# A new order of work on all five engines, and 16 matmuls that nothing reads

## The chip, the cores and the metric

One core of one Trainium2 chip runs one program: five engines, each working through its own list of instructions in order, with semaphores between them. The metric is the device time of one execution in microseconds. Before the change three runs took 555.11, 556.52 and 561.5 us, with a median of 556.52 us. The profiled execution took 555.37 us; its span, from the first to the last recorded instruction, is 553.4 us.

## What is computed

Four sequences of 1024 tokens with 256 channels pass through a token mixer and a feed-forward part, each with a layer norm ahead and behind and a residual. Cut to what matters:

```
xn   = layernorm(x)
q,k  = silu(conv4(xn Wq^T)), silu(conv4(xn Wk^T))     # 4 heads of 64
v    = silu(conv4(xn Wv^T));  beta = sigmoid(xn Wb^T)
q,k  = q/|q|, k/|k|
delta: per chunk  T = inverse of a unit lower-triangular matrix of k k^T beta
                  u = T (beta v) - T (beta k) S;  o = q S + mask(q k^T) u
                  S = S + k^T u                        # carried from chunk to chunk
fir  = causal filters of length 3, 15 and 63 over v, per channel
p    = softmax(gates(xn)/temp), clipped and shifted    # 5 weights per head
o    = p0 fir3 + p1 fir15 + p2 fir63 + p3 delta + p4 v
x    = x + layernorm(rmsnorm(o) Wo^T)
x    = x + layernorm(sigmoid(xr Wr^T) * (relu(xk Wk2^T)^2 Wv2^T))   # xr, xk mix a token with the one before
```

Everything is float32.

## The kernel before, in words

The program runs in three stages that overlap at their borders.

**First stage.** For each of the 4 sequences (index b) and each quarter of 256 tokens (index q): VectorE takes the row statistics (`a_row_stats`), GpSimd the powers and most normed rows (`a_power`, `a_norm`; the first rows are VectorE's `a_first`), TensorE transposes the normed rows (`a_xT`, L1431) and multiplies them by Wv (`a_proj`, L1442), ScalarE and VectorE do the four-tap convolution (`a_tap` L702, `a_conv` L1045) and the silu (L709), TensorE turns the values again (`a_win`, L1454, transposes), and ScalarE copies them out twice (`a_win_out` L714, `a_vb` L723). The gates' matmuls and their softmax lie in between (`a_gate` L1465, `gates_shifted`, `gates_exponent`, `gates_mixed`). `fir_gates` (L1514) ends the stage on TensorE. The first transposes need the identity matrix, which lies in the tile `cst` and comes with the DMA of L285.

**Filters.** 64 filter tiles of four matmuls each (`fir_tile`, L1497), gated on VectorE (L1106), summed on GpSimd (L516, L518) and turned on TensorE (L1506). From the 32nd tile on, the q and k projections of the first chunks are mixed in.

**Chunks.** 16 chunks of 64 tokens (index n or m). A chunk's projections (`proj`, L1558) come up to 8 chunks ahead of its use. SyncE issues every DMA of the program, in one list: `window_in(m)` (L336) fetches the normed tokens of chunk m for `proj(m)`; `gram_store` (L373) puts k's products into DRAM; `block_in` (L386) and `diag_in` (L398) bring them back as blocks and diagonals; GpSimd inverts the blocks of 4 chunks at a time (`solve_begin`, 15 `solve_column`s); `solved_store` (L390) stores the inverse and `solved_in(n)` (L436, 4 DMAs) and `products_in(n)` (L414 and L419, 6 DMAs) bring what `low_first(n)` (L1610 on TensorE) needs; `values_in` (L344), `direct_in` (L352) and `rows_in` (L360) bring values and input rows, `rows_out` (L365) stores the result. Then TensorE does `low_first`, `low_second`, `off_first`, `off_second`, `scan_kq`, `scan_u`, `scan_so`, `o_turn` (L1694), `y_rows`, `x_turn`, `ffn_k` (L1738), `ffn_r`, `ffn_v`, with VectorE, ScalarE and GpSimd between every two of them.

**What sets the order.** Nothing is scheduled by the hardware or a compiler: each engine's block ends in a long written-out list of calls such as `proj(9, 0, 1); scan_u(1); ...`, and each call begins with its semaphore waits, so a call whose input is late holds all that stands behind it on its engine. A `block_in` waits until the blocks before it are solved, a `window_in(m)` waits until all four projections of chunk m-2 are done, `solved_in` waits for `solved_store` to land.

## Time and profile before

| | us |
|---|---|
| median of 3 runs (lowest, highest) | 556.52 (555.11, 561.5) |
| profiled execution | 555.37 |
| its span | 553.4 |
| TensorE busy in the span | 493.1 (89%) |
| TensorE weight loads | 393.6 (71%) |
| VectorE busy | 386.7 (70%) |
| ScalarE busy | 338.0 (61%) |
| GpSimd busy | 330.3 (60%) |

Busy times are those of the records; the ends of matmuls are modelled and a matmul at the lower clock counts as longer, so a busy TensorE is not TensorE at its best. Each float32 matmul stands in the trace as two instructions, each transpose as one. The granted clock of TensorE is told as a share of 2.4 GHz: 1.00 is 2.4 and 0.50 is 1.2 GHz. Its mean over this execution is 0.973. SyncE shows up as SPq, the time in which it issues DMAs.

### The profile page before, as it was taken

What the parts mean: (1) busy time and instruction counts of PE and PEld (TensorE: products, weight loads), DVE (VectorE), ACT (ScalarE), POOL (GpSimd) and SP (SyncE); (2) the same over time, 40 slices, a digit from 0 to 9 for tenths busy, and PEclk for the clock granted to TensorE, in tenths of its full rate; (3) what the DMA queues carried; (4) which work ended last, traced back from release to release, by engine and by line L of the source; (5) the groups of instructions that cost most, each with busy time, mean ns of one, the idle gap of its engine ahead of it and who ended that gap; (6) DMA issues with size and microseconds to landing.
All of it is one profiled execution on the core that took longest, in us unless ns stands there. A gap on an engine that the chain in (4) does not pass through costs nothing.

```text
span 553.4 us, 23792 instructions
## 1 busy us (share of the span) xinstructions
PE 493.1 (89%) x9588; PEld 393.6 (71%) x9588; DVE 386.7 (70%) x1001; ACT 338.0 (61%) x965; POOL 330.3 (60%) x411
## 2 busy tenths in 40 slices
PE   0799969999999889789899999999979899999974
PEld 0677747667777667677787878887757778878763
DVE  4599994558678874773768788779663567666564
ACT  4499993114443664364666776585763577587762
POOL 6788404873335880485665379755567876756853
PEclk9999988999999999997999999999997899999998
DMA  8984445999443463454544453543443144343011
GB/s 278 233 262 135 153 154 138 227 221 190 86 72 78 79 144 49 87 91 73 121 83 89 90 109 67 128 72 61 84 102 58 32 119 98 83 95 80 23 39 38
DMA packets 155740, 61.11 MB, mean 110 GB/s; under 512 B 125040, under 2 KB 147440, under 8 KB 155632
## 3 DMA queue, kind: packets, MB, share of 16 engines
q1 hardware_dynamic: 155632, 59.61, 48.4%
q8 instruction: 76, 1.25, 0.9%
q14 instruction: 32, 0.26, 0.2%
HBM read 40.62 MB, written 18.95 MB: 108 GB/s over the span
## 4 chain that ended last, share of the span: by engine, by line
PE 34%; issue 18%; SPq 15%; POOL 15%; DVE 10%; DMA 3%; ACT 3%; POOLq 0%; DVEq 0%; ACTq 0%
PE bank L1497 9%; PE bank L1558 6%; POOL arena L543 3%; PE bank L1701 3%; PE bank L1442 2%; SPq L436 2%; SPq L386 2%; PE bank L1594 2%; DVE cva L1045 2%; PE bank L1506 2%; SPq L419 2%; PE bank L1738 2%; POOL arena L605 2%; SPq L398 1%; PE bank L1454 1%
## 5 line engine op out<-in xcount | busy, mean ns | idle before, releaser
L1125 DVE SCALAR_TENSOR_TENSOR arena<-bank,small,arena 128x256 f32<-128x256 f32 x192 | 91.2, 481 | 11.8 <-ACT arena L765 7.1
L516 POOL TENSOR_TENSOR seq<-seq 128x256 f32<-128x256 f32 x32 | 23.3, 728 | 64.0 <-DVE seq L1106 56.8
L1106 DVE TENSOR_TENSOR seq<-bank,seq 128x384 f32<-128x384 f32 x64 | 34.7, 555 | 25.9 <-PE bank L1497 21.9
L1497 PE MATMUL bank<-arena 128*64 128x192 f32 x512 | 50.8, 334 | 0.1
L765 ACT ACTIVATE arena<-bank,small 128x256 f32<-128x256 f32 x64 | 29.7, 471 | 29.2 <-PE bank L1558 29.0
L543 POOL TENSOR_TENSOR arena<-seq,powers 128x16 f32<-128x16 f32 x16 | 46.5, 2908 | 0.1
L1497 PEld LDWEIGHTS bank<-arena 128*64 128x64 f32 x512 | 33.3, 136 | 10.3 <-issue 4.1
L1558 PE MATMUL bank<-arena,w_k 128*128 128x268 f32 x128 | 37.0, 419 | 3.8 <-DMA arena<-xnT_scratch 2.5
L625 POOL TENSOR_TENSOR arena<-arena,neg_half 128x8 f32<-128x8 f32 x15 | 25.1, 1671 | 23.0 <-DVE arena L1213 22.9
L1558 PE MATMUL bank<-arena,w_q 128*128 128x268 f32 x128 | 35.8, 403 | 0.0
L1738 PE MATMUL bank<-seq,w_fk 128*128 128x256 f32 x120 | 32.1, 414 | 1.2 <-DVE seq L1265 1.0
L841 ACT ACTIVATE arena<-arena 128x64 f32<-128x64 f32 x128 | 32.2, 336 | 1.6 <-DMA arena<-v_scratch 1.1
L1701 PE MATMUL bank<-w_o,arena 128*128 128x256 f32 x120 | 31.3, 406 | 0.0
L1558 PEld LDWEIGHTS bank<-arena,w_k 128*128 128x128 f32 x128 | 23.3, 198 | 10.2 <-issue 3.5
L759 ACT ACTIVATE fir<-bank 128x512 f32<-128x512 f32 x16 | 9.5, 596 | 32.7 <-PE bank L1506 32.7
L1701 PE MATMUL bank<-w_r,seq 128*128 128x256 f32 x120 | 29.4, 388 | 0.0
L1701 PE MATMUL bank<-w_fv,seq 128*128 128x256 f32 x120 | 29.2, 386 | 0.0
L587 POOL TENSOR_TENSOR seq<-seq 128x30 f32<-128x30 f32 (+7 forms) x60 | 26.2, 436 | 4.7
L1738 PEld LDWEIGHTS bank<-seq,w_fk 128*128 128x128 f32 x120 | 23.4, 203 | 5.4 <-DVE seq L1265 1.8
L1265 DVE SCALAR_TENSOR_TENSOR seq<-seq,small,arena 128x256 f32<-128x256 f32 x60 | 26.7, 498 | 0.3
L1454 PE MATMUL bank<-cst,seq 128*128 128x128 f32 x128 | 20.8, 299 | 6.4 <-ACT fir L723 5.6
L1558 PEld LDWEIGHTS bank<-arena,w_q 128*128 128x128 f32 x128 | 22.3, 191 | 4.9 <-issue 1.5
(231 smaller groups left out, 1432.7 us busy)
## 6 DMA issues: line engine op xcount, KB each, us to landing
arena<-v_scratch SPq DMA_DIRECT2D x64, 128.0 KB, 3.2
...
```

The lines of the kernel that those rows point to most:

```text
L543: pool.tensor_tensor(rk, ssel[:, slot_of(n)], powers[:, :, :], ALU.pow).then_inc(s["norms"], 1)
L587: last = pool.tensor_tensor(into, into, part, ALU.add)
L765: act.activation(cv[:, t], proj_bank(m, t)[:, 0:B * (C + PAD)].rearrange("p (b t) -> p b t", b=B)[:, :, PAD:], ACT.Copy, scale=conv_w[:, 1 ...
L841: last = act.activation(vp[:, u, :], v_c[:, u, :], ACT.Copy, scale=rk[:, 0, u:u + 1])
L1106: nc.vector.tensor_tensor(fprod[:, q % (2 * FPAIRS), :], bank[fir_bank(q)][:, 0:2 * ROW], fgate[:, q // (TILES // 2), :], ALU.mult).then_i ...
L1125: nc.vector.scalar_tensor_tensor(cv[:, t], ps[:, :, j:j + C], conv_w[:, 1 - t // 2, t % 2, j:j + 1], cv[:, t], ALU.mult, ALU.add).then_inc ...
L1265: nc.vector.scalar_tensor_tensor(dst[:, hf].rearrange("p (b t) -> p b t", b=B), dx[:, hf].rearrange("p (b t) -> p b t", b=B), mu[:, i, hf: ...
L1454: last = nc.tensor.transpose(bank[4 + pr][:, P * k:P * k + P], vT[:, pr, at_:at_ + P], ident)
L1497: last = mm(out_[HH[i], 1 - hh], vwin[:, P * pr + 64 * hh + d, :], toep[:, g % NB, :, :, cin, :], start=True, stop=True)
L1558: last = mm(proj_bank(m, 2 * kind + g)[:, 0:B * (C + PAD)], w["kq"[kind]][:, kh, P * g:P * g + P], xwin4[:, m % 2, kh], start=(kh == 0), s ...
L1701: last = mm(dst[:, 256 * j:256 * j + 256], lhs[:, kh, P * j:P * j + P], wt[:, kh, :], start=(kh == 0), stop=(kh == 1))
L1738: last = mm(k_bank(n)[:, 256 * oh:256 * oh + 256], w["fk"][:, kh, P * oh:P * oh + P], xk[:, kh, :], start=(kh == 0), stop=(kh == 1))
```

## The change

The lists of calls of all five engines are replaced by others. The 2112 calls of before are all there again, each once and on the same engine, so no instruction is removed; only their order differs. Added are one memset on GpSimd and 16 matmuls on TensorE whose results nothing reads: nine `warm_first` over a zeroed part of `gates`, and seven `warm_gap` over Wv. Each is 128 x 128 by 128 x 512, so two instructions over 512 columns. The counts that other calls wait for on the semaphore `half_set` rise by one with the added memset.

```diff
             def constants_set():
+                pool.memset(gates[:, 0:4], 0.0).then_inc(s["half_set"], 1)
                 pool.memset(neg_half[:, :], -0.5).then_inc(s["half_set"], 1)
...
-            constants_set(); toep_clear(); a_power(0, 0); a_power(0, 1); a_norm(0, 2); a_norm(0, 3); a_power(1, 0); a_norm(1, 0); a_norm(1, 1)
+            toep_clear(); constants_set(); a_power(0, 0); a_power(0, 1); a_norm(0, 2); a_norm(0, 3); a_power(1, 0); a_norm(1, 0); a_norm(1, 1)
...
-            toep_clear_late(); temperature(); a_xT_out(0, 0); a_xT_out(0, 1); a_tap(0, 0); a_tap(0, 1); a_xT_out(0, 2); a_tap(0, 2); a_tap(0, 3)
...
+            temperature(); toep_clear_late(); a_xT_out(0, 0); a_xT_out(0, 1); a_tap(0, 0); a_tap(0, 1); a_xT_out(0, 2); a_tap(0, 2); a_xT_out(0, 3)
...
+            def warm_first(k):
+                if k == 0:
+                    pe.wait_ge(s["half_set"], 1)
+                mm(bank[5][:, :], gates[:, 0], gates[:, 0:4], start=True, stop=True)
+
+            def warm_gap(k):
+                if k == 0:
+                    pe.wait_ge(s["a_xT_out"], 4 * B)
+                mm(bank[0][:, :], w["v"][:, 0, 0:P], w["v"][:, :, :], start=True, stop=True)
```

Three places of the new lists follow. Numbers of lines in the changed kernel are one lower than before for the same call on TensorE.

**TensorE, its first instructions.** Before:

```order
L1431 MATMUL bank<-cst,seq 128x128 x8
L1442 MATMUL bank<-seq,w_v 128x259 x4
L1431 MATMUL bank<-cst,seq 128x128 x4
L1442 MATMUL bank<-seq,w_v 128x259 x8
L1431 MATMUL bank<-cst,seq 128x128 x4
```

With the change (L1806 is `warm_first`):

```order
L1806 MATMUL bank<-gates 128x512 x8
L1430 MATMUL bank<-cst,seq 128x128 x4
L1806 MATMUL bank<-gates 128x512
L1430 MATMUL bank<-cst,seq 128x128 x4
L1441 MATMUL bank<-seq,w_v 128x259 x4
```

Eight of the added matmuls stand ahead of the first transposes and one behind them. On SyncE the DMA of `cst`, the 13th in the list before, is now the 7th, and the small parameters come third where they came second.

**TensorE, from the last gate matmuls (L1465) to the first filter tiles (L1497).** Before:

```order
L1465 MATMUL bank<-fir,w_gate 32x256 x8
L1454 MATMUL bank<-cst,seq 128x128 x8
L1472 MATMUL bank<-cst,fir 128x128 x2
L1442 MATMUL bank<-fir,w_v 128x259 x4
L1454 MATMUL bank<-cst,seq 128x128 x32
L1514 MATMUL bank<-cst,gates 64x128 x12
L1497 MATMUL bank<-arena 64x2x3x32 x32
```

With the change (L1811 is `warm_gap`, L1453 the `a_win` transposes):

```order
L1471 MATMUL bank<-cst,fir 128x128 x2
L1453 MATMUL bank<-cst,seq 128x128 x8
L1811 MATMUL bank<-w_v 128x512 x2
L1453 MATMUL bank<-cst,seq 128x128 x4
L1811 MATMUL bank<-w_v 128x512
L1453 MATMUL bank<-cst,seq 128x128 x8
L1811 MATMUL bank<-w_v 128x512 x3
L1453 MATMUL bank<-cst,seq 128x128 x4
L1811 MATMUL bank<-w_v 128x512
L1453 MATMUL bank<-cst,seq 128x128 x8
L1513 MATMUL bank<-cst,gates 64x128 x12
```

Seven matmuls that feed nothing now stand between the last groups of transposes. On ScalarE `gates_exponent` stands five calls later than before.

**SyncE, from the first `solved_store` (L390).** Before:

```order
L390 DMA solved_scratch<-seq 128x1024
L386 DMA seq<-gram_scratch 16x16x16 x4
L436 DMA arena<-solved_scratch 32x8x32 x4
L373 DMA gram_scratch<-arena 64x512 x2
L436 DMA arena<-solved_scratch 32x8x32 x4
L386 DMA seq<-gram_scratch 16x16x16 x8
L398 DMA arena<-gram_scratch 64x8x1 x4
L373 DMA gram_scratch<-arena 64x512 x2
L436 DMA arena<-solved_scratch 32x8x32 x4
L386 DMA seq<-gram_scratch 16x16x16 x4
L352 DMA arena<-v_scratch 64x8x64 x2
L336 DMA arena<-xnT_scratch 128x4x67 x2
```

With the change:

```order
L390 DMA solved_scratch<-seq 128x1024
L373 DMA gram_scratch<-arena 64x512 x2
L336 DMA arena<-xnT_scratch 128x4x67 x2
L436 DMA arena<-solved_scratch 32x8x32 x4
L373 DMA gram_scratch<-arena 64x512 x2
L436 DMA arena<-solved_scratch 32x8x32 x4
L386 DMA seq<-gram_scratch 16x16x16 x4
L436 DMA arena<-solved_scratch 32x8x32 x4
L373 DMA gram_scratch<-arena 64x512 x2
L386 DMA seq<-gram_scratch 16x16x16 x12
L352 DMA arena<-v_scratch 64x8x64 x2
```

Counted in DMAs from this `solved_store` on, `window_in(9)` ends at 41 before and at 5 now, `products_in(2)` at 51 and 45, `solved_in(3)` at 45 and 61, `products_in(3)` at 69 and 55. Ahead of it, from `window_in(6)` to the `solved_store`, 33 DMAs become 29. Late in the list, from `gram_store(14)` through `gram_store(15)`, 24 DMAs become 12; from there through `block_in(15)` it is 8 in both. On GpSimd `fir_sum(31)` now stands ahead of the first solve, where it stood inside it.

## Rows read from the trace of the kernel before

**Rows 1.** Windows by stage: length, busy of PE, PEld, DVE, ACT, POOL, clock, DMA share, GB/s

```profile
40.00:60.00 20.00, 19.87 (x146) 16.51 (x145) 19.64 (x68) 19.41 (x52) 13.50 (x12) 1.00 0.35 115
...
130.00:180.00 50.00, 50.00 (x676) 36.09 (x673) 39.10 (x89) 21.93 (x56) 19.99 (x30) 1.00 0.50 95
180.00:220.00 40.00, 34.88 (x852) 27.32 (x854) 27.98 (x68) 24.08 (x73) 22.47 (x40) 1.00 0.51 94
220.00:300.00 80.00, 72.45 (x1839) 59.98 (x1831) 54.42 (x135) 45.93 (x140) 46.73 (x62) 0.94 0.49 92
...
400.00:540.00 140.00, 126.14 (x3029) 103.81 (x3025) 87.01 (x228) 92.39 (x290) 96.78 (x111) 0.96 0.33 73
```

**Rows 2.** Timeline of the start: start us, us, engine, line, operation, count, idle before and releaser

```profile
1.09 5.22 POOL L494 MEMSET arena<- 128x6144 f32 x1
...
9.10 0.67 SPq L285 DMA_DIRECT2D cst<-consts  x1
...
15.78 1.12 PE L1431 MATMUL bank<-cst,seq 128*128 128x128 f32 x4 [15.78 <-DMA cst<-consts]
...
18.55 3.40 PE L1442 MATMUL bank<-seq,w_v 128*128 128x259 f32 x8
...
20.53 0.47 ACT L702 ACTIVATE cva<-bank,small 128x256 f32<-128x256 f32 x1 [1.13 <-PE bank L1442]
...
22.23 1.91 PE L1442 MATMUL bank<-seq,w_v 128*128 128x259 f32 x8
```

**Rows 3.** Timeline of GpSimd: the memset nearest in size to the added one

```profile
176.91 0.53 POOL L525 MEMSET arena<- 128x520 f32 x1
```

**Rows 4.** End of the first stage: TensorE's timeline, one window, ScalarE's copies from 78

```profile
70.83 1.09 PE L1454 MATMUL bank<-cst,seq 128*128 128x128 f32 x8
...
83.05 1.94 PE L1454 MATMUL bank<-cst,seq 128*128 128x128 f32 x8 [0.50 <-ACT fir L723]
...
86.21 1.61 PE L1514 MATMUL bank<-cst,gates 128*64 128x128 f32 x24
...
74.00:88.00 14.00, 8.28 (x62) 6.54 (x61) 8.72 (x16) 12.63 (x29) 0.00 (x0) 0.76 0.27 76
...
L714 ACT ACTIVATE arena<-bank 128x512 f32<-128x512 f32 x7 | 4.2, 599 | 1.1 <-PE bank L1454 1.1
```

**Rows 5.** Chain of waits, 170 to 260 us: three of its pieces (start us, us, what)

```profile
180.43 0.38 SPq L336
...
200.66 4.43 DMA solved_scratch<-seq
...
250.37 1.05 PE bank L1610 x64
```

**Rows 6.** Waits of TensorE, 180 to 260 us: us in total, times, longest

```profile
PE bank L1558 <- DMA arena<-xnT_scratch: 2.5, 2, 2.0
PE bank L1610 <- DMA seq<-gram_scratch: 2.2, 1, 2.2
```

**Rows 7.** Windows of 4 us around these two waits

```profile
232.00:236.00 4.00, 2.34 (x5) 1.85 (x6) 1.47 (x3) 0.15 (x1) 3.76 (x6) 0.65 0.32 48
...
248.00:252.00 4.00, 1.77 (x68) 1.60 (x68) 3.76 (x10) 1.31 (x6) 3.45 (x8) 0.78 0.29 39
...
252.00:256.00 4.00, 4.00 (x25) 2.81 (x27) 0.00 (x0) 3.43 (x12) 2.75 (x7) 0.50 0.47 97
256.00:260.00 4.00, 4.00 (x167) 3.41 (x161) 0.87 (x2) 1.04 (x5) 0.00 (x0) 0.87 0.66 110
```

**Rows 8.** Around 411 us: timelines of VectorE and TensorE, and one window

```profile
411.17 0.19 DVE L1158 TENSOR_SCALAR seq<-seq 128x32 f32<-128x32 f32 x1 [2.87 <-DMA seq<-gram_scratch]
...
411.29 0.70 PE L1570 MATMUL bank<-cst,arena 64*32 64x4 f32 x64 [1.93 <-issue]
...
413.35 0.65 PE L1694 MATMUL bank<-cst,arena 128*128 128x128 f32 x4 [1.36 <-DVE arena L1218]
...
410.00:420.00 10.00, 6.31 (x201) 5.47 (x202) 4.38 (x11) 4.43 (x14) 6.28 (x12) 0.70 0.42 70
```

425 lines of the change are left out of this document (212 added, 213 removed).

## The prediction

> **What bounds the kernel now.** I read the windows by stage first, then the chain of waits through the stages in which TensorE is not full, then the waits and clocks at the places where that chain leaves SyncE. Four things are to be seen.
>
> First stage: from 40 to 60 us VectorE is busy 19.64 and ScalarE 19.41 of 20 us [rows 1]. It is bound by their work; no order makes it shorter than they are, but it can begin earlier and end tighter. It begins late: TensorE waits until 15.78 us for `cst`, issued at 9.10 and the last input to come [rows 2].
>
> Filters and the first projections: TensorE is busy 50.00 of 50 us from 130 to 180 [rows 1]. No instruction is removed there, so I count nothing.
>
> The passage to the chunks: from 180.43 to 250.37 us the chain consists of SyncE issuing DMAs, with one landing of 4.43 us after the `solved_store` at 200.66, and it ends at `low_first(3)` [rows 5]. TensorE is idle 5.1 of 40 us before 220 and 7.6 of the next 80 [rows 1]. Two of its waits there are for DMAs: 2.0 us for tokens (the input of `proj(9)`), 2.2 us for products (the input of `low_first(3)`) [rows 6]. Around both the clock falls to its lower level [rows 7].
>
> Late chunks: TensorE is busy 126.14 of 140 us from 400 on [rows 1]. At 411 us VectorE has waited 2.87 us for the blocks of the last solve, and behind it TensorE is idle 1.93 and 1.36 us and runs slow [rows 8].
>
> **The start.** GpSimd first clears `toep` (5.22 us, rows 2) from about 0.7 us, as soon as it clears anything now, then the gates' part. 512 columns cost about what 520 do, 0.53 us [rows 3]. So TensorE's first added matmul starts at about 6.4 us. Its price comes from the projection matmuls: eight instructions of 259 columns took 3.40 us at 18.55 and 1.91 at 22.23, so 0.425 and 0.239 us each [rows 2]; the clock is told as 1.00 in both, but the durations say that the first eight ran at the lower level. For 512 columns and two instructions that is 1.68 or 0.94 us a matmul. TensorE before needed from 15.78 to about 22.0 us, 6.2 us, until its matmuls became fast. If that is so again, four of the eight are slow (6.7 us) and four fast (3.8 us), and the eight end at 16.9 us. Then one fast group of transposes (8 in 1.09 us, rows 4, so 0.55), the ninth matmul beside ScalarE's copy, a second group and half of a fast projection (0.96 us): the first tap of ScalarE comes at about 19.7 us, against 20.53 [rows 2], the second further ahead, since its half is fast too. That is 0.8 to 1.3 us; I take 1.0. If the clock rises after half that time, the eight end at 15.3 us and 2.5 us are won. If it doesn't rise at all, they end at 19.9, everything behind stays slow, and the first tap comes at 25.5 us: 5.0 us lost. As VectorE and ScalarE are full from there on, all of it reaches the end. The earlier DMA of `cst` pays only in so far as the added matmuls leave TensorE free for it. `temperature` ahead of `toep_clear_late` saves VectorE some 0.3 us; it is hidden behind TensorE. The DMAs that slide back (two weights, `toep` tiles) are wanted after 85 us.
>
> **The gap.** At the end of the stage the transposes run slow: 8 in 1.94 us against 8 in 1.09 earlier. From 74 to 88 us the mean clock is 0.76, ScalarE, which has all the copies to do, is busy 12.63 of 14 us, and 1.1 us of what it lacks is waiting for these transposes [rows 4]. The seven added matmuls take TensorE 0.94 us each, 6.6 us in all. TensorE is idle 5.7 us there, and its work at the lower clock would shrink by some 2.5: room for them, but one or two will stand in front of a group of transposes that is ready. At full clock the last group (4 of the 8, so half) gains 0.4 us, `fir_gates` (1.61 us, rows 4) up to 0.8, ScalarE's waits about 0.7 of the 1.1: together 1.9. I take off 0.8 for one matmul in the way and 0.3 for `gates_exponent`, which stands five ScalarE calls later (about half a microsecond each, by the tap of rows 2), with VectorE's work on the gates behind it before `fir_gates`. Left: 0.8 us; bounds -1.5 (two in the way, clock not kept) and +1.9.
>
> A page bears on why plain matmuls are used here. The rows show transposes at the lower level until `fir_gates`, whose 24 matmul instructions in 1.61 us are the first other work [rows 4]. The Trainium skill, "TensorE: Matmul & The Clock Gate", part 4 on the transpose, says that transposes don't count as activity for the clock as matmuls do. By that rule the reordering alone would win nothing here and the added matmuls all of the 1.9 us; the trace agrees so far as it goes.
>
> **SyncE's list, 180 to 250 us.** From the `solved_store` at 200.66 to the landing before 250.37, 69 DMAs were issued in 48 us, 0.70 us each, almost without a wait.
> A: `window_in(9)` comes 36 DMAs earlier, so `proj(9)` no longer waits for it. That is the 2.0 us, and the slow clock from 232 to 236 and a little beyond: 0.35 of 4 us, 1.4. Sum 3.4.
> B: what `low_first(3)` waits for last was DMA 69 and is now 61 (`solved_in(3)`; `products_in(3)` is 55): 8 x 0.70 = 5.6 us earlier. The `solved_store` itself can come up to 1.4 us earlier, as `fir_sum(31)` (two operations of 0.73 us) leaves the solve. The wait of 2.2 us goes, and the slow clock behind it: 0.22 + 0.50 + 0.13 of 4 us each [rows 7], 3.4, less 0.5 for the part of it that is the idle time itself. Sum 5.1.
> What is moved back: `block_in(4)` by one place, which is wanted only at the second solve; `solved_in(3)`, counted; `window_in(10)` and `diag_in(6)`, behind `products_in(4)`, where `proj(10)` and `k_sums(6)` come some 5 us after they land. What is moved ahead and may wait: `window_in(9)` needs `proj(7)` whole, and `solved_in(0)`, the start of all chunks, is queued behind it. Until `solved_store` has landed, 4.43 us, it costs nothing.
>
> **Late.** C: `gram_store(15)` has 12 DMAs fewer ahead of it, 8.4 us at 0.70, and `block_in(15)` follows at the same distance. VectorE's wait of 2.87 us goes. The clock's 0.70 over ten microseconds is 3.0 us at most, of which I count 2.5 [rows 8]. Sum 5.4. `products_in(10)` moves behind it and lands some 6 us later; `low_first(10)` too is now later in TensorE's list.
>
> A, B and C together are 13.9 us if nothing else ends just behind each wait. Something usually does: the windows show TensorE idle in small pieces all through these stages, on the way over VectorE, GpSimd and back. Bounds 0 and 13.9; I take half, 7.0. Elsewhere the new lists are as full as the old ones and I count nothing, with 3 us either way.
>
> **The sum.** 1.0 + 0.8 + 7.0 = 8.8 us. 555.4 - 8.8 = 546.6 us for a profiled execution; the median of the runs is 1.1 us above the profiled one, so 547.7 us.
>
> **Rivals.**
> (a) All of A, B and C, and the early rise of the clock: 13.9 + 2.5 + 0.8 = 17.2, so 539.3 us. For it speaks that from 260 to 400 us TensorE is nearly full, so that what is won before is passed on. Against it, that after a wait for SyncE there are always other engines in the chain. Chance 0.15.
> (b) The order brings nothing: each removed wait is followed by another, or SyncE, which has the same DMAs to issue, holds the passage as long as before. Then only start and gap are left, 1.8 us, and with the 3 us of elsewhere 552 to 558, most likely 554.7 us. A page has this case too: the Trainium skill, "DMA: Bandwidth & Descriptors", section "Issuing engines are not separate DMA queues", says that the time to issue a DMA is usually small beside the DMA. By it the place of a DMA in the list would hardly matter, and this is the case that would come. The trace speaks against it: 0.70 us an issue and 69 in a row are longer together than the one landing among them, 4.43 us. Chance 0.25.
> (c) Slower: the matmuls over zeros at the start don't raise the clock. Then the nine take 15.1 us of TensorE between 6.4 us and the first projections, and 5.0 us are lost; it turns from gain to loss where more than about five of the nine run slow, that is where the clock rises later than 8 us after the first. With (b) besides: 556.5 + 5.0 - 0.8 = 560.7 us. A late `proj(7)`, more than 3 us later than before, would come to the same through `solved_in(0)`. Chance 0.12.
> The forecast itself has 0.48.
>
> **How the numbers follow.** A measurement of this kernel tells about 1%, 5.6 us, from no change, so faster is below 551 us and slower above 562. The forecast's own range is 542 to 553. Faster: nearly all of (a), nine tenths of the forecast, a little of (b): 0.15 + 0.43 + 0.02 = 0.60. Slower: a good part of (c) and of mishaps elsewhere: 0.11. The rest, 0.29, lies within 1%. The range takes in the forecast, most of (a) and (b), and reaches 538 to 558.
>
> **What will show it.** Start: eight 512-column matmuls from about 6.4 us, their slow ones counted by duration, and the first tap before 20.5 us. Gap: clock 1.00 through to the filters, and the first filter tile some 2 us earlier, with the gain of the start. A: no wait of `proj(9)` for tokens. B: `low_first(3)` without a wait, 5 us or more before 250. C: `blocks_scaled(3)` without a wait. Wrong would be the forecast if `low_first(3)` still waits, then for `solved_in(3)`, or if the gain at 250 us is gone again by 400.

## The result: three and a half per cent faster, outside the range

| | before | changed |
|---|---|---|
| median of 4 runs, same chip (us) | 555.82 | 536.59 |
| lowest, highest | 555.08, 561.5 | 536.39, 542.69 |
| ratio (95% interval) | | 0.9659 (0.9566 to 0.9753) |
| profiled execution, its span | 555.37, 553.4 | 536.39, 534.6 |
| mean granted clock | 0.973 | 0.979 |

The gain is 19.2 us at the median and 18.8 in the span. The forecast had 8.8, and its range for the median was 538 to 558. A second comparison on another chip gave 539.66 against 556.44, ratio 0.9708 (0.9658 to 0.9758). Here and below a ratio leaves out executions more than 1.5% above the fastest of their kernel, and a median does not.

Windows of the changed kernel, columns as in [rows 1]; they answer to [rows 1, 4]:

```profile
40.00:60.00 20.00, 19.82 (x146) 16.33 (x145) 19.39 (x63) 20.00 (x55) 14.03 (x13) 1.00 0.53 147
74.00:88.00 14.00, 12.42 (x111) 8.99 (x112) 9.92 (x20) 9.69 (x21) 2.34 (x4) 1.00 0.30 82
...
130.00:180.00 50.00, 49.10 (x731) 36.93 (x728) 42.30 (x98) 22.35 (x58) 23.74 (x33) 1.00 0.53 109
180.00:220.00 40.00, 37.10 (x875) 29.79 (x874) 24.88 (x59) 22.05 (x65) 18.22 (x36) 0.83 0.47 90
...
220.00:300.00 80.00, 75.18 (x1996) 63.09 (x1996) 59.58 (x146) 52.99 (x162) 50.54 (x66) 1.00 0.47 89
400.00:540.00 140.00, 119.28 (x2808) 98.90 (x2808) 85.23 (x229) 91.77 (x291) 93.27 (x111) 0.97 0.32 71
```

The reader is to see two opposite things. The clock is now 1.00 at the end of the first stage (0.76 before) and from 220 to 300 (0.94 before). But from 180 to 220, where it was 1.00 [rows 1], it is 0.83: the change has a new slow stretch.

**Start.** TensorE's timeline, columns as in [rows 2]:

```profile
6.46 9.21 PE L1806 MATMUL bank<-gates 128*128 128x512 f32 x16 [6.46 <-POOL eps_root L486]
15.51 0.60 PE L1430 MATMUL bank<-cst,seq 128*128 128x128 f32 x4
```

These are eight matmuls in 9.21 us. At 0.94 each (the fast price of the prediction) they would take 7.5, so two or three were slow, not four. Their weight loads follow each other at 0.86 us until about 10.8 us and at 0.43 from there, 4.3 us behind the first. The first tap of ScalarE:

```profile
18.43 0.47 ACT L702 ACTIVATE cva<-bank,small 128x256 f32<-128x256 f32 x1 [0.28 <-PE bank L1441]
```

It comes 2.1 us earlier than 20.53 [rows 2]. This time scatters: 19.20 to 21.29 us in seven profiles with the old first stage, 17.78 to 18.94 in eight with the new one and all 16 matmuls.

**The filters' own new wait.** Timeline and windows of TensorE:

```profile
116.84 2.13 PE L1557 MATMUL bank<-arena,w_k 128*128 128x268 f32 x4 [3.16 <-DMA arena<-xnT_scratch]
...
112.00:116.00 4.00, 1.68 (x17) 1.09 (x17) 3.06 (x9) 0.60 (x1) 2.89 (x4) 1.00 1.26 189
116.00:120.00 4.00, 3.16 (x12) 2.04 (x14) 0.03 (x1) 0.00 (x0) 0.00 (x0) 0.57 0.89 195
```

`proj(0, 0, 0)`, which stood behind `fir_tile(40)`, now stands behind `fir_tile(35)`, and waits 3.16 us for `window_in(0)`; the clock falls at the end of the wait and stays at 0.50 for 3.4 us.

**The new slow stretch.** TensorE's timeline and windows at the first chunk:

```profile
203.21 0.72 PE L1609 MATMUL bank<-arena,seq 16*32 16x16 f32 x64 [1.03 <-issue]
...
204.99 1.79 PE L1593 MATMUL bank<-arena 64*64 64x128 f32 x16
...
208.00:212.00 4.00, 3.38 (x44) 2.31 (x44) 1.23 (x4) 1.13 (x3) 0.00 (x0) 0.50 0.27 37
212.00:216.00 4.00, 4.00 (x99) 3.62 (x100) 1.81 (x4) 1.23 (x3) 0.00 (x0) 0.50 0.47 86
```

**The solves.** The four `solved_store` DMAs on SyncE's queue in the changed kernel:

```profile
195.12 0.34 SPq L390 DMA_DIRECT2D solved_scratch<-seq  x1
...
252.11 0.34 SPq L390 DMA_DIRECT2D solved_scratch<-seq  x1
...
342.92 0.34 SPq L390 DMA_DIRECT2D solved_scratch<-seq  x1
...
428.35 0.35 SPq L390 DMA_DIRECT2D solved_scratch<-seq  x1
```

and the last three in the kernel before (the first, at 200.66, is in [rows 5]):

```profile
263.61 0.42 SPq L390 DMA_DIRECT2D solved_scratch<-seq  x1
...
352.22 0.35 SPq L390 DMA_DIRECT2D solved_scratch<-seq  x1
...
446.24 0.59 SPq L390 DMA_DIRECT2D solved_scratch<-seq  x1
```

They come 5.5, 11.5, 9.3 and 17.9 us earlier, and the end 18.8. Behind the fourth lie 107.2 us of the span before and 106.2 now. The chain of waits names the same place: from 180 to 250 us it was SyncE [rows 5]; now it runs over the columns of the second solve on GpSimd and goes to SyncE only behind them:

```profile
PE 36%; POOL 26%; issue 16%; ACT 7%; SPq 5%; DVE 5%; DMA 3%; POOLq 0%; ACTq 0%; DVEq 0%
...
251.78 0.26 POOL seq L587
252.11 4.56 DMA solved_scratch<-seq
256.69 1.54 SPq L436
```

(the first line gives the shares of the span by engine: GpSimd 15% and SyncE's queue 15% before, 26% and 5% now).

**Where the lead grows.** The lead of the changed kernel, from the start of the same work in both traces. The last two columns are a second profile of the same changed kernel, from the second comparison:

| point | before | changed | lead | changed again | lead |
|---|---|---|---|---|---|
| first tap | 20.53 | 18.43 | 2.1 | 18.05 | 2.5 |
| first filter tile | 87.65 | 83.34 | 4.3 | 82.97 | 4.7 |
| banks cleared (TensorE) | 196.09 | 190.41 | 5.7 | 191.59 | 4.5 |
| `o_turn(0)` | 226.36 | 224.59 | 1.8 | 225.41 | 1.0 |
| `o_turn(2)` | 279.81 | 266.45 | 13.4 | 268.29 | 11.5 |
| `o_turn(5)` | 344.72 | 336.60 | 8.1 | 339.76 | 5.0 |
| `o_turn(7)` | 388.29 | 377.74 | 10.5 | 382.52 | 5.8 |
| `o_turn(9)` | 436.27 | 418.16 | 18.1 | 423.22 | 13.1 |
| end of the span | 553.4 | 534.6 | 18.8 | 537.9 | 15.5 |

Two profiles of one kernel are up to 5.1 us apart. What agrees in both is the gain up to the first filter tile (4.3 and 4.7), the loss up to `o_turn(0)`, the gain from there to `o_turn(2)` (11.6 and 10.6), the loss of 5 to 7 us behind it, whose cause is not known, and the gain from `o_turn(7)` to `o_turn(9)` (7.6 and 7.3).

### The profile page after: what moved, and what is told of

Read it like the earlier page. It is cut to its first block, busy times and chain, and to the rows that moved or that the text cites. A ratio compares the mean times of both kernels' runs of the same rounds, so it can differ in the third digit from the quotient of the medians.

```text
span 534.6 us, 23856 instructions
## 1 busy us (share of the span) xinstructions
PE 495.0 (93%) x9620; PEld 396.8 (74%) x9620; DVE 385.0 (72%) x1001; ACT 336.8 (63%) x965; POOL 329.6 (62%) x412
## 4 chain that ended last, share of the span: by engine, by line
PE 36%; POOL 26%; issue 16%; ACT 7%; SPq 5%; DVE 5%; DMA 3%; POOLq 0%; ACTq 0%; DVEq 0%
PE bank L1496 8%; PE bank L1557 7%; PE bank L1593 4%; POOL arena L543 4%; POOL seq L587 3%; POOL seq L585 3%; POOL arena L625 3%; PE bank L1441 2%; POOL arena L559 2%; POOL arena L556 2%; PE bank L1806 2%; POOL arena L605 2%; PE bank L1700 2%; PE bank L1505 2%; POOL arena L620 2%
## 5 line engine op out<-in xcount | busy, mean ns | idle before, releaser
L1125 DVE SCALAR_TENSOR_TENSOR arena<-bank,small,arena 128x256 f32<-128x256 f32 x192 | 92.0, 482 | 11.5 <-ACT arena L765 6.8
L1496 PE MATMUL bank<-arena 128*64 128x192 f32 x512 | 47.7, 333 | 0.2 <-DVE seq L1106 0.2
L1496 PEld LDWEIGHTS bank<-arena 128*64 128x64 f32 x512 | 35.0, 138 | 10.0 <-issue 4.7
L1700 PE MATMUL bank<-w_o,arena 128*128 128x256 f32 x120 | 29.8, 391 | 1.4 <-ACT arena L826 1.4
L1557 PEld LDWEIGHTS bank<-arena,w_k 128*128 128x128 f32 x128 | 23.5, 199 | 10.1 <-issue 6.3
L1737 PE MATMUL bank<-seq,w_fk 128*128 128x256 f32 x120 | 29.5, 389 | 0.0
L1265 DVE SCALAR_TENSOR_TENSOR seq<-seq,small,arena 128x256 f32<-128x256 f32 x60 | 28.4, 521 | 0.0
L605 POOL TENSOR_TENSOR arena<-arena 128x512 f32<-128x512 f32 x15 | 19.2, 1279 | 13.8 <-DVE arena L1288 13.5
L620 POOL TENSOR_TENSOR arena<-arena,neg_half 128x2 f32<-128x2 f32 x15 | 11.5, 768 | 25.9 <-ACT arena L891 25.7
```

The source lines that it names most:

```text
L605: pool.tensor_tensor(y_out, t3, x1[:, n % 2], ALU.add).then_inc(s["y_out"], 1)
L1125: nc.vector.scalar_tensor_tensor(cv[:, t], ps[:, :, j:j + C], conv_w[:, 1 - t // 2, t % 2, j:j + 1], cv[:, t], ALU.mult, ALU.add).then_inc ...
L1496: last = mm(out_[HH[i], 1 - hh], vwin[:, P * pr + 64 * hh + d, :], toep[:, g % NB, :, :, cin, :], start=True, stop=True)
L1557: last = mm(proj_bank(m, 2 * kind + g)[:, 0:B * (C + PAD)], w["kq"[kind]][:, kh, P * g:P * g + P], xwin4[:, m % 2, kh], start=(kh == 0), s ...
L1700: last = mm(dst[:, 256 * j:256 * j + 256], lhs[:, kh, P * j:P * j + P], wt[:, kh, :], start=(kh == 0), stop=(kh == 1))
L1737: last = mm(k_bank(n)[:, 256 * oh:256 * oh + 256], w["fk"][:, kh, P * oh:P * oh + P], xk[:, kh, :], start=(kh == 0), stop=(kh == 1))
```

## Experiments

All medians below are in us; "beside" names the median of the kernel before on the same chip and in the same call. Its single executions scatter over 8 us and more (553.3 to 563.9 in 29 of them), partly with the mean clock (the correlation of span and clock is -0.76 in 19 executions and -0.63 in all 87 beside these runs). Points inside a trace say where time went, but they come from one execution each and scatter too, by the table above. Line numbers shift by up to 10 between kernels.

### Which part of the lists

First the new lists only up to the end of the first stage, with the 16 matmuls, and the old ones behind:

```diff
-new lists to the end
+new lists up to fir_gates(1), gates_mixed(), fgate_out(1), a_norm(3, 3), v_store(3); old lists behind
```

> The new lists, with the 16 added matmuls, up to the end of the first stage (on each engine up to the first filter's work), the old lists behind it. In the changed kernel the first filter tile came at 83.34 us instead of 87.65, 4.3 us earlier. Theory 1, the stages add: 4.3 us are won and reach the end, about 551.5 us. Theory 2, what the first stage wins is waited away in the old lists behind it, since TensorE is full there but SyncE's chain from 180 us hangs on DMAs: under 1.5 us is left, 554 us or more.

Measured: 557.34 beside 558.17, ratio 0.9971 (0.9932 to 1.0011). The first filter tile comes at 83.78 and the cleared banks at 191.03, so the 4 to 5 us are there. `o_turn(0)` comes at 227.29, no earlier than before (226.36): the clock was at 0.50 from 206 us for 17 us. The second solve begins at 230.62, where it began at 230.85. So the 5.1 us that start and gap bring to the cleared banks are lost at the door of the chunks.

Then the reverse:

```diff
-new lists, warm_first and warm_gap
+old lists up to the same calls, none of the 16 matmuls; new lists behind
```

> The old lists and no added matmul in the first stage, the new lists from the filters on. The changed kernel's gain behind the first filter tile is 18.8 - 4.3 = 14.5 us. Theory 1, the stages add: about 541.5 us. Theory 2, the new lists behind need the earlier start: less than 10 us, over 546 us.

Measured: 546.24 beside 558.17, ratio 0.9777 (0.9711 to 0.9844). By the ratios about two thirds to three quarters of the gain lie behind the first stage. The `solved_store`s at 199.88, 259.18, 348.37 and 437.83.

The changed kernel without the 16 matmuls:

```diff
-            warm_first(0); ... warm_first(8); warm_gap(0); ... warm_gap(6)
```

> The changed kernel without any of the 16 added matmuls, all its lists kept. Theory 1: the added matmuls bring half of the first stage's gain, above all by the clock at its end: 1.5 to 3 us are lost, 538 to 540 us, and the clock is at its lower level near 80 us again; the first tap of ScalarE hardly moves from 18.43 us, since TensorE is free for the transposes at about 13.7 us but slow. Theory 2: they bring all of the 4.3 us or more, 541 us or more. Theory 3: they bring nothing, the order does it all: 536 to 537 us.

Measured: 543.91 (535.1 to 545.14) beside 558.17, four executions, too few and too far apart to price the matmuls at the end. First filter tile at 86.11: of the 4.3 us there the lists alone give 1.5, the matmuls 2.8. TensorE's first transposes:

```profile
13.80 1.08 PE L1438 MATMUL bank<-cst,seq 128*128 128x128 f32 x4 [13.80 <-DVE seq L1038]
```

They begin at 13.80, 2 us before those of [rows 2]: `cst`, sent earlier, is there, and VectorE's first rows end the wait. The eight matmuls of the changed kernel end only at 15.5, so they stand in the way of these transposes and pay it back by the clock.

### The start, the gap and what swallowed them

The base is the changed kernel once more:

> The changed kernel once more, as the base for the three that run beside it on this chip. 536 to 543 us. The 19 runs of the kernel before on the last chip lay between 553.4 and 561.7 us with mean clocks between 0.957 and 0.975, so I expect its runs too to differ by several microseconds, the longer ones at the lower mean clock. The stretch at the lower clock from about 205 us should be there again.

Measured: 539.66 beside 556.44, ratio 0.9708 (0.9658 to 0.9758); banks cleared 191.59, lower clock from about 205 us again.

Without the nine first matmuls:

```diff
-            warm_first(0); ... warm_first(7); a_xT(0, 0); warm_first(8); a_xT(0, 1)
+            a_xT(0, 0); a_xT(0, 1)
```

> The changed kernel without the nine matmuls ahead of the first transposes (the seven later ones stay). By the prediction the start is worth 1.0 us: first tap of ScalarE up to 20.5 us instead of 18.43, the last 1.0 to 2.1 us of which the first filter tile keeps, so 84.4 to 85.4 us instead of 83.3. Theory one (each microsecond won at the start reaches the end): 1 to 2.5 us above the changed kernel. Theory two (VectorE, which begins 0.9 us later in the changed kernel, holds the stage): nothing is lost, within 0.5 us.

Measured: 540.39, 0.7 more than the base, within the scatter. ScalarE's timeline:

```profile
18.52 0.47 ACT L704 ACTIVATE cva<-bank,small 128x256 f32<-128x256 f32 x1 [1.13 <-PE bank L1449]
```

With them the first tap came at 18.43 and 18.05, so they win 0.1 to 0.5 us there. More comes behind it: the second tap at 20.25 against 19.30 and 18.93, the first filter tile at 84.30 against 83.34 and 82.97.

Without the seven of the gap:

```diff
-            warm_gap(0); ... warm_gap(6)
```

> The changed kernel without the seven matmuls between the last transposes of the first stage. By the prediction they are worth 0.8 us (bounds -1.5 and 1.9). The run without all 16 had its first filter tile at 86.1 us against 83.3, 2.8 us later, and the start has perhaps 1 to 2 of them. So: first filter tile 84.2 to 85.2 us, clock 0.76 or so from 74 to 88 us, 1 to 2 us above the changed kernel at the end. If the clock stays at 1.00 there without them, the order alone keeps it.

Measured: 539.25, 0.4 below the base, although the clock from 74 to 88 us is down and the first filter tile comes at 84.76, 1.8 later. Its windows, with TensorE's wait for `window_in(0)` (us in total, times, longest):

```profile
74.00:88.00 14.00, 9.69 (x83) 8.21 (x83) 8.39 (x17) 9.03 (x18) 1.00 (x2) 0.63 0.26 71
...
116.00:120.00 4.00, 4.00 (x28) 2.97 (x29) 2.50 (x7) 0.34 (x1) 1.75 (x4) 1.00 0.79 161
...
PE bank L1565 <- DMA arena<-xnT_scratch: 0.8, 1, 0.8
```

and the base:

```profile
116.00:120.00 4.00, 2.42 (x16) 1.78 (x18) 0.62 (x3) 0.00 (x0) 0.02 (x1) 0.89 0.98 224
...
PE bank L1557 <- DMA arena<-xnT_scratch: 3.5, 1, 3.5
```

The seven matmuls brought TensorE to `proj(0, 0, 0)` 1.0 us earlier (free at 114.07 instead of 115.09), but the tokens landed 1.7 us later (117.58 instead of 115.86), so 3.5 us of waiting stand against 0.8, and the clock falls behind the long wait alone. The earlier arrival explains only 1.0 of these 2.7 us. In the six profiles with this call at this place the tokens land 4.8 to 7.8 us behind the issue of the second DMA of `window_in(0)`, and the 4.8 is this run without the seven. Without the nine first matmuls TensorE comes later than in the base and waits longer still:

```profile
PE bank L1565 <- DMA arena<-xnT_scratch: 3.8, 1, 3.8
```

What sets the time to land wasn't found. The wait itself can be avoided by giving TensorE other work, so the call was moved:

```diff
-            fir_turn(31); proj(0, 0, 0); fir_tile(36); fir_tile(37); fir_turn(32); proj(0, 1, 0)
+            fir_turn(31); fir_tile(36); fir_tile(37); fir_turn(32); proj(0, 0, 0); proj(0, 1, 0)
```

> The changed kernel with proj(0, 0, 0) five calls later in TensorE's list, behind fir_tile(36), fir_tile(37) and fir_turn(32). In the changed kernel it waits 3.16 us for window_in(0), which lands only at 116.6 us, and the clock is at its lower level for the 3.4 us behind. If wait and clock both go and TensorE, full until 180 us, passes the gain on: banks cleared at 186 to 188 us instead of 190.4, and 2 to 4 us less at the end. Rival: the token mixing behind the projections was not short of time and the next late thing (the first solve on GpSimd) holds the passage at 200 us: within 1 us of the changed kernel at the end, although the wait is gone.

Measured: 534.07, 5.6 below the base, ratio 0.9595 (0.954 to 0.9651). One of its executions took 944.58 us (last section) and it was the profiled one, so its trace doesn't show what the move does and the kernel ran again:

> The kernel with proj(0, 0, 0) five calls later once more, as the base for the three beside it and for a profile of an ordinary execution (the five timed runs of it lay between 531.32 and 537.9 us, against 539.66 for the changed kernel). 531 to 537 us. If the reason is the one I give, TensorE has no wait for the tokens of window_in(0) near 113 us, the clock stays at 1.00 through 120 us, and the cleared banks come at about 186 us.

Measured: 538.33 beside 557.42, ratio 0.9633 (0.9586 to 0.968). The wait for the DMA is gone in this profile and the cleared banks come at 188.45, 2.0 and 3.1 earlier than in the two profiles of the changed kernel. In the five profiles that have this move and all 16 matmuls they come at 186.7 to 189.3, against 190.4 and 191.6. The two windows:

```profile
112.00:116.00 4.00, 4.00 (x40) 2.74 (x37) 2.97 (x9) 0.60 (x1) 2.85 (x5) 1.00 1.19 195
116.00:120.00 4.00, 2.36 (x11) 1.93 (x11) 1.73 (x4) 0.14 (x1) 1.84 (x3) 1.00 1.03 238
```

A wait of 1.6 us for VectorE takes part of its place (TensorE is busy 2.36 of 4 us). In three other profiles with the move TensorE still waits for the tokens, 0.8 to 2.3 us. So the move brings 1 to 5 us to the cleared banks by the five profiles. At the end the direction is the same in both calls and the size isn't settled: 5.6 us within one call, 1.4 to 4.2 by the ratios of the other. A part of the 5.6 can come from the stretch of the next section: in the profile of the second call the clock was at 0.50 there for 3.4 us only, where it was 13.7 in the changed kernel. Four of the five other executions of the first call have a mean clock of 0.987 to 0.990, its base 0.972 to 0.980.

### The slow stretch at 205 us

The matmuls of `proj(8)` just ahead of the stretch are issued twice:

```diff
-                for kh in range(HALVES):
+                for kh in (0, 1, 0, 1) if (m, kind) == (8, 0) else (0, 1):
                     last = mm(proj_bank(m, 2 * kind + g)[:, 0:B * (C + PAD)], w["kq"[kind]][:, kh, P * g:P * g + P],
```

(with `proj(0, 0, 0)` later as well)

> The same, and besides the matmuls of proj(8, 0, 1) and proj(8, 0, 0) issued twice in place (same inputs, same output, 4 instructions of 268 columns more in each, 1.14 us at full clock). Theory: the clock falls at about 205 us because TensorE has only matmuls of 4, 16 and 32 columns and small waits between them from 199.9 us on; one wide group more in the wait of 1.03 us before low_first(0) keeps it up. Then the 13.6 us at 0.50 go, o_turn(0) comes 2 to 4 us earlier in relation to the cleared banks (34 us behind them in the changed kernel), and the end 1 to 4 us earlier. Rival one: the clock falls all the same, and the copies cost 1 to 2 us. Rival two: the clock stays up, but the chain there is GpSimd's and VectorE's, and nothing is gained at o_turn(2).

Measured: 535.84, 2.5 below the kernel without the copies, ratio 0.9603 (0.9557 to 0.965).

> The best kernel of the study (the changed one, proj(0, 0, 0) five calls later, proj(8) twice) once more: 533 to 537 us, ratio 0.958 to 0.963. If the ratio is 0.966 or above, its lead over the changed kernel (0.966 and 0.971) isn't more than its scatter. The clock should be 1.00 from 200 to 220 us again.

Measured: 535.16 beside 558.1, ratio 0.9568 (0.9518 to 0.9618), the lowest ratio of the study. In its profiled execution the clock is at its upper level from the start to the last microseconds (in tenths, 40 slices):

```profile
PEclk9999999999999999999999999999999999999997
...
204.00:208.00 4.00, 2.97 (x48) 2.22 (x47) 1.74 (x5) 1.81 (x5) 0.00 (x0) 1.00 0.31 37
```

The copies don't fill the pause ahead of `low_first(0)`. They stand before it, and it is as long as ever (1.03 us in the changed kernel, here 1.01; in the profile of the first call):

```profile
201.31 0.72 PE L1617 MATMUL bank<-arena,seq 16*32 16x16 f32 x64 [1.09 <-issue]
```

What the stretch costs can be read over all 19 ordinary profiles, whatever their lists, from the time that the clock is at 0.50 between the cleared banks and `o_turn(0)`:

| clock at 0.50 | profiles | cleared banks to `o_turn(0)` | cleared banks to the second solve |
|---|---|---|---|
| 0 to 3.4 us | 9 | 29.8 to 31.2 | 33.6 to 35.1 |
| 10.1 us | 1 | 32.4 | 34.7 |
| 13.7 to 17.1 us | 9 | 33.6 to 36.3 | 36.1 to 39.6 |

In the mean the stretch goes with about 4 us at `o_turn(0)` and about 3 at the start of the second solve, with old chunk lists (two of the nine in the last row) as with new ones. The first row holds five kernels with the old lists, the three profiles with the copies, and one with the later `proj(0, 0, 0)` and no copies. The copies keep the clock up from 200 to 220 us in all three profiles that have them. Two more kernels with the later call and no copies, which have other changes besides, stand in the last row. So the copies very likely prevent the stretch. What they are worth at the end isn't separated: copies and the later call together give 0.6 to 1.4% over the changed kernel, by the ratios.

And the gap's matmuls once more, in the kernel with the later call and the copies:

```diff
-            warm_gap(0); ... warm_gap(6)
```

> The changed kernel with proj(0, 0, 0) later and proj(8) twice, without the seven matmuls between the last transposes. With them it took 535.84 us (ratio 0.9603) beside the kernel before. In the changed kernel the seven brought nothing (539.25 without, 539.66 with), I think because what they won, 1.8 us at the first filter tile, was waited away for window_in(0). That wait is gone here: so the median should be 1 to 2 us above 535.84 (ratio 0.962 to 0.964), banks cleared at 189 us instead of 187.6. If the ratio stays at 0.960 or below, the seven bring nothing here either and another reason is needed.

Measured: 540.2 beside 558.77, ratio 0.9615 (0.9563 to 0.9666), against 0.9603 and 0.9568 with them. First filter tile 85.44 against 83.22. That is in the direction expected, 0.1 to 0.5%, and within the intervals. The expectation that the wait for `window_in(0)` is gone here failed, so this run doesn't price the seven without it:

```profile
PE bank L1565 <- DMA arena<-xnT_scratch: 2.3, 1, 2.3
```

### SyncE's list: A, B and C

In the old lists:

```diff
-            solved_store(0); ... direct_in(1); window_in(9)
+            solved_store(0); window_in(9); ... direct_in(1)
-            diag_in(6); ... direct_in(2); products_in(3)
+            products_in(3); diag_in(6); ... direct_in(2)
-            block_in(14); rows_out(5); values_in(9); products_in(10); gram_store(15); rows_in(8); block_in(15)
+            block_in(14); gram_store(15); block_in(15); rows_out(5); values_in(9); products_in(10); rows_in(8)
```

> The kernel before, with only three moves in SyncE's list: window_in(9) right behind the first solved_store (A), products_in(3) ahead of diag_in(6), window_in(10) and what follows (B), gram_store(15) and block_in(15) right behind block_in(14) (C). Theory 1, SyncE's order was the cause of the gain behind the first stage and its three waits were worth nearly what stood in my sum as their upper bound, 13.9 us: 9 to 14 us won, 542 to 547 us. Theory 2, half of it as forecast: 7 us, 549 us. Theory 3, without the new lists of the other engines the removed waits are followed by others: under 3 us, over 553 us.

Measured: 564.54 beside 558.17, ratio 1.0091 (1.0042 to 1.014): slower. Up to `o_turn(1)` it has won 3.2 us (248.11 against 251.35), at `o_turn(2)` nothing is left (280.76 against 279.81). The wait for products is gone and the one for tokens is down to 0.5 us, and the second `solved_store` still comes at 264.35. C costs: ScalarE takes the values of chunk 9 before it takes anything else, and `values_in(9)` now stood behind `gram_store(15)`, which had to wait for k's products until 401.74. Waits of ScalarE:

```profile
ACT arena L843 <- DMA arena<-v_scratch: 8.0, 1, 8.0
```

Taken back inside the new lists:

```diff
-            solved_store(0); gram_store(5); window_in(9); ... products_in(3); diag_in(4); solved_in(3)
+            solved_store(0); gram_store(5); ... direct_in(1); solved_in(3); window_in(9); ... direct_in(2); products_in(3)
-            block_in(14); gram_store(15); diag_in(14); block_in(15); rows_out(5); rows_in(8); products_in(10)
+            block_in(14); diag_in(14); rows_out(5); rows_in(8); products_in(10); gram_store(15); block_in(15)
```

> The kernel with proj(0, 0, 0) later, and in SyncE's list the three moves A, B and C of the prediction taken back inside the new lists: window_in(9) 38 DMAs later, products_in(3) behind direct_in(2) and solved_in(3) at its early place, gram_store(15) and block_in(15) behind products_in(10). The forecast valued the three at 13.9 us singly and 7.0 together. Theory one (the forecast): 6 to 14 us slower than its base. Theory two (alone in the old lists they brought nothing, so they bring little here too): within 2 us. Theory three (the lists are fitted to each other; other calls now stand at the places where they stood before and wait for them): slower by about 3 us for A and B, and 3 us for C, with waits of TensorE for window_in(9) and for products in the trace.

Measured: 544.62, 6.3 above its base of 538.33, ratio 0.975 (0.9707 to 0.9792). At `o_turn(2)` it is 3.1 us behind its base and at `o_turn(7)` 0.7, less than two profiles of one kernel differ there. So what A and B bring by then is small or nothing, and not resolved. At `o_turn(9)` it is 8.9 behind. VectorE and TensorE wait for the last blocks:

```profile
404.91 0.19 DVE L1164 TENSOR_SCALAR seq<-seq 128x32 f32<-128x32 f32 x1 [6.58 <-DMA seq<-gram_scratch]
...
407.09 1.12 PE L1702 MATMUL bank<-cst,arena 128*128 128x128 f32 x4 [6.62 <-DVE arena L1224]
```

C is real, and larger than forecast, but only in the new lists: 8.2 us between `o_turn(7)` and `o_turn(9)`, where the two profiles of the changed kernel differ by 0.3. There TensorE and ScalarE have k's products of chunk 15 ready when SyncE wants them. SyncE's queue in the changed kernel:

```profile
389.76 1.37 SPq L373 DMA_DIRECT2D gram_scratch<-arena  x2
...
392.95 2.67 SPq L386 DMA_DIRECT2D seq<-gram_scratch  x4
```

and before, `gram_store(15)` and `block_in(15)` again:

```profile
404.99 1.12 SPq L373 DMA_DIRECT2D gram_scratch<-arena  x2
...
407.90 1.78 SPq L386 DMA_DIRECT2D seq<-gram_scratch  x4
```

The blocks are asked for 15.0 us earlier, of which 10.5 are the lead at `o_turn(7)`.

### The late lists

```diff
-new lists to the end
+new lists up to o_turn(7), low_in(9), low_out(9), solve_begin(3), direct_in(8); what is left in the old order behind
```

> The kernel with proj(0, 0, 0) later, its new lists up to o_turn(7) on every engine and the calls that are left in the order of before behind it (70 of 125 places differ on TensorE, 83 of 136 on VectorE, 42 of 53 on SyncE). The changed kernel won 10.5 us up to o_turn(7) and 8.3 more behind it, 5.4 of which the forecast gave to C. If the late gain belongs to the late order: 6 to 9 us slower than its base, with VectorE's wait for the last blocks near 395 us back. If it comes from what is ready early, because all is earlier by then: less than 3 us.

Measured: 548.81, 10.5 above its base, ratio 0.9842 (0.9798 to 0.9887). At `o_turn(7)` it is 1.3 us behind the base, at `o_turn(9)` 11.6, and VectorE waits 2.5 us for the last blocks again. The late gain belongs to the late order, and most of it arises around the last solve.

### Can a few calls give it?

The idea so far is that the solves pace the chunks. In the kernel before GpSimd waits in the middle of the second solve:

```profile
260.05 0.71 POOL L610 TENSOR_TENSOR arena<-arena,neg_half 128x2 f32<-128x2 f32 x1 [4.84 <-ACT arena L865]
```

That is `pow_y(1)`, which in the new list stands behind the solve's last column. Alone in the old lists:

```diff
-            pow_y(1); halo(1); solve_column(1, 12); solve_column(1, 13); solve_column(1, 14)
+            halo(1); solve_column(1, 12); solve_column(1, 13); solve_column(1, 14); pow_y(1)
```

> The kernel before with one call moved: pow_y(1) on GpSimd behind solve_column(1, 14), where it stood three columns ahead of it and was waited for 4.84 us in the middle of the second solve (260.05 us, for a sum of ScalarE), and it itself takes 0.71. Theory (the four solves pace the chunks: in every trace so far the end lies 104 to 108 us behind the fourth solved_store): the second solved_store at about 258 us instead of 263.6, the fourth 3 to 5 us earlier, the end too, so 553 us beside 557. Rival (SyncE's list or TensorE is what limits): the second solved_store earlier, the fourth and the end within 1 us of before.

Measured: 557.41 beside 558.77, ratio 0.997 (0.994 to 0.9999). The second solve, from its first memset to its store, takes 31.6 us instead of 32.8, and the `solved_store` behind it comes at 264.91, not at the 258 expected. The wait has moved, as GpSimd's waits around the solve show:

```profile
POOL arena L616 <- ACT arena L885: 3.7, 2, 2.1
POOL arena L611 <- ACT arena L867: 1.6, 1, 1.6
```

C alone, with the values kept ahead:

```diff
-            direct_in(9); block_in(14); rows_out(5); values_in(9); products_in(10); gram_store(15); rows_in(8); block_in(15)
+            values_in(9); direct_in(9); block_in(14); gram_store(15); block_in(15); rows_out(5); products_in(10); rows_in(8)
```

> The kernel before with move C alone, and values_in(9) kept ahead of it, which in the earlier run of A, B and C waited behind gram_store(15) and cost 7.88 us on TensorE. By the forecast C is worth 5.4 us. By the solves: gram_store(15) can't be issued before about 401.7 us, when k's products of chunk 15 are ready in the old order, 3.3 us earlier than before; so the last solve begins 3 us earlier and the end comes about 3 us earlier. If the forecast's full C were right, VectorE's wait of 2.87 us goes and 5 us are won. Slower than before if rows_out(5) and products_in(10), now behind, are late.

Measured: 562.58, ratio 1.0047 (1.0011 to 1.0082), slower again. This time the input rows are late; waits of ScalarE and their DMA on SyncE's queue (406.21 before):

```profile
ACT arena L875 <- DMA arena<-x: 8.6, 1, 8.6
...
413.08 1.30 SPq L360 DMA_DIRECT2D arena<-x  x2
```

Both together, and `fir_sum(31)` ahead of the first solve:

```diff
-            pow_y(1); halo(1); solve_column(1, 12); ... solve_column(1, 14)
+            halo(1); solve_column(1, 12); ... solve_column(1, 14); pow_y(1)
-            direct_in(9); block_in(14); rows_out(5); values_in(9); products_in(10); gram_store(15); rows_in(8); block_in(15)
+            values_in(9); direct_in(9); block_in(14); gram_store(15); block_in(15); rows_out(5); products_in(10); rows_in(8)
-            norms(0); solve_begin(0); solve_column(0, 0); solve_column(0, 1); fir_sum(31)
+            fir_sum(31); norms(0); solve_begin(0); solve_column(0, 0); solve_column(0, 1)
```

> The kernel before with six calls moved, all for the solves: pow_y(1) behind the second solve, fir_sum(31) ahead of the first, and values_in(9), gram_store(15), block_in(15) earlier on SyncE. If the solves pace the chunks, these few calls give the sum of their parts: first solved_store 1.4 us earlier, second 6 to 7, fourth 7 to 9, the end 6 to 9 us earlier, nearly half of what the new lists gain. If only the lists as a whole can give it: within 3 us of before.

Measured: 562.74, ratio 1.0026 (0.9983 to 1.007): nothing. The first solve is 0.6 us shorter (16.5 instead of 17.1) and the second 4.2 (28.6 instead of 32.8), but the second begins 39.6 us behind the cleared banks instead of 34.8, and at the last one the input rows are late again (7.2 us of ScalarE's waiting). The late second solve has a cause of its own: in this profile the clock was at 0.50 from 211.9 us for 13.7 us, as in the changed kernel. So this run doesn't test the three edits free of it.

C alone once more, without the moves of `pow_y(1)` and `fir_sum(31)`, and now with the rows ahead too:

```diff
-            block_in(14); gram_store(15); block_in(15); rows_out(5); products_in(10); rows_in(8)
+            block_in(14); rows_in(8); gram_store(15); block_in(15); rows_out(5); products_in(10)
```

> The kernel before with the last blocks ahead once more, now with both DMAs that stood ahead of gram_store(15) and that others wait for, values_in(9) and rows_in(8), kept ahead. In the run before it ScalarE waited 8.6 us for the input rows of rows_in(8), issued at 413.1 instead of 406.2 us, and the copy of the blocks came behind that. Theory: without that wait the last solve begins 3 us earlier than before (gram_store(15) at 401.7 us, since k's products are not ready sooner), the fourth solved_store and the end too: 555 to 557 us beside 558.8. Rival: rows_in(8) itself waits for the residual of chunk 7 and holds gram_store(15) as long: no change. Slower by 1 us or more if another of the 12 DMAs that are now later is wanted at once (products_in(10) for low_first(10)).

Measured: 558.5 beside 558.1, ratio 0.9991 (0.9957 to 1.0025). The last solve begins 21.4 us behind `o_turn(7)`, 3.5 sooner than the 24.9 of before, as expected. But the solve then takes 35.1 us instead of 33.0, and 109.1 us lie behind its store instead of 107.2: 3.5 won, 4.0 given back. All of these moves in one kernel were not tried.

### The solves in all of it

From the profiles, us; "begin" is the solve's memset on GpSimd, "tail" the span behind the fourth store:

| kernel | 2nd begin, store | 4th begin, store | tail | span |
|---|---|---|---|---|
| before | 230.9, 263.6 | 413.2, 446.2 | 107.2 | 553.4 |
| changed | 227.3, 252.1 | 399.8, 428.4 | 106.2 | 534.6 |
| new lists behind the first stage | 233.1, 259.2 | 408.1, 437.8 | 104.1 | 541.9 |
| A, B, C in the old lists | 232.1, 264.4 | 420.3, 450.1 | 107.8 | 557.9 |
| new first stage, old lists behind | 230.6, 260.1 | 416.2, 447.4 | 110.0 | 557.4 |
| C, values ahead | 231.2, 265.1 | 419.8, 450.9 | 111.2 | 562.1 |
| three edits for the solves | 234.7, 263.3 | 417.8, 449.6 | 111.7 | 561.2 |
| C, values and rows ahead | 232.9, 265.9 | 413.5, 448.5 | 109.1 | 557.6 |
| proj(0, 0, 0) later | 222.0, 248.6 | 399.7, 429.0 | 106.2 | 535.1 |
| the same, A, B, C back | 223.6, 251.5 | 406.6, 437.2 | 105.8 | 543.0 |
| the same, new to seven | 225.4, 252.9 | 406.9, 439.3 | 108.4 | 547.7 |
| proj(8) twice, repeat | 221.3, 248.0 | 393.0, 423.0 | 104.9 | 527.9 |

The spans differ by 34 us, the fourth store by 28, the tail by 7.6. That is a correlation in twelve profiles, and a weaker one than it looks, since a delay anywhere early moves store and end alike. Two edits bear it out, A, B and C taken back and the old order from `o_turn(7)` on: what holds the last solve back holds the end back. The one edit on GpSimd's own list alone, `pow_y(1)`, didn't bear it out. The second solve takes 32.8 us before and 24.8 to 27.9 in all twelve profiles with the new lists behind the first stage; the fourth 33.0 before and 28.5 in the changed kernel.

## Why the prediction missed

The forecast was 10.0 us short in the span. Two steps of it failed. The largest is the term C: "`gram_store(15)` has 12 DMAs fewer ahead of it", sized 5.4 us and halved to 2.7; 7.6 and 7.3 us were measured there, and the DMAs alone give nothing without the order of the other engines. The other is "Elsewhere the new lists are as full as the old ones and I count nothing", with "I count nothing" for the filters: up to `o_turn(2)` several microseconds were lost and more won at places that the sum doesn't have. Neither of the two signs that the text names for being wrong came: `low_first(3)` doesn't wait, and the gain at 250 us isn't gone by 400. By the table of leads:

- **Start**, 1.0 forecast, 2.1 and 2.5 measured at the first tap. The mechanism is partly wrong. The first tap is nearly as early without the nine matmuls (18.52): most of the gain there is the earlier `cst`, of which the text said that it pays only in so far as the matmuls leave TensorE free. With them the projections behind are fast from the first; that wins about 1 us more by the first filter tile. The clock rose earlier than it was taken to: 4.3 us behind the first matmul, not 6.2.
- **Gap**, 0.8 forecast. Without the seven the first filter tile comes 1.8 and 2.2 us later, about the upper bound of 1.9. The clock stayed at 1.00 as said. Without the seven it was 0.63 and 0.76 there. These rows agree with the Trainium skill, "TensorE: Matmul & The Clock Gate", part 4, by which transposes don't count as activity like matmuls do. At the end of the kernel no run resolves what the seven bring.
- **Filters**, "No instruction is removed there, so I count nothing". This step failed. TensorE met `proj(0, 0, 0)`, moved ahead, and a DMA that had not come: 3.16 us of waiting and 3.4 us at the lower clock. Moving that one call gave 5.6 us beside the changed kernel in one call and 1.4 to 4.2 in the other. A move of a consumer ahead has to be held against its DMA as carefully as a DMA moved back.
- **180 to 225 us**. The prediction has nothing there. The lead falls from 5.7 to 1.8 (4.5 to 1.0 in the second profile), with the clock at 0.50 for 13.7 us.
- **A and B**, 8.5 forecast, halved 4.3. The waits went, all as described: from 180 to 260 us TensorE waits for no DMA. Between the cleared banks and `o_turn(7)` the lead grows by 4.8 and 1.3 us in the two profiles. That this is near 4.3 is luck, as it is made of other things. The two moves alone are gone by `o_turn(2)`, since the second solve doesn't come sooner by them, and taken back in the new lists they cost 0.7 us at `o_turn(7)`. The 11.6 us won between `o_turn(0)` and `o_turn(2)` come with a second solve that begins 3.6 us earlier and is 7.9 us shorter. The text looked at how full TensorE is ("as full as the old ones"), not at what GpSimd has between the columns of a solve. That the shorter solve is the cause is argued from the chain of waits and the table of solves; no edit shows it by itself.
- **C**, 5.4 forecast, halved 2.7; 7.6 and 7.3 measured between `o_turn(7)` and `o_turn(9)`, 8.2 by taking it back. Of the 4.9 us missing here 2.7 come from halving, and the whole 5.4 is too small besides. Its reason was wrong too: the text gives it to 12 DMAs fewer ahead of `gram_store(15)`. In the old lists the move is worth nothing (four kernels): k's products, the values or the rows are then what is late, and in the kernel that has values and rows ahead the 3.5 us won are lost again behind. It needs the new order of the other engines; which of their calls, no run tells.
- **Rival (b)** had the right fear for single moves and the wrong one for the whole: each removed wait was followed by another in every kernel with old chunk lists. The page named there, the Trainium skill, "DMA: Bandwidth & Descriptors", "Issuing engines are not separate DMA queues", calls the time to issue a DMA usually small. Here 69 DMAs took 48 us, 0.70 each, and the place in SyncE's list decides 6.6 us of VectorE's waiting. So the measurement is against using that rule for a list of this length.
- **Rival (c)** didn't come: the matmuls over zeros do raise the clock.
- **Rival (a)**, 539.3 us, was the nearest number, for other reasons than its own.

By size, in the first profile: 2.5 us of the 10.0 are start and gap, 4.9 C, 1.4 the filters (net of their loss), and 1.2 the rest from 180 us on. In the second profile the miss is 6.7 us: start and gap 2.9, C 4.6, the filters -0.2 and the rest -0.6. So the shares of start, gap and C hold in both, and the other two are within what one kernel scatters. What stays open: which of the calls in the new lists shorten the second solve, since `pow_y(1)` alone doesn't; what lets the clock fall at 205 us in some kernels and not in others; and why the tail is 107.2 to 111.7 us in kernels with the old late lists and 104.1 to 107.5 with the new ones.
